# A four-stage transformer forward: weights split in pieces beside the first batch, returned rows summed inside the second attention, rows normalized by ScalarE

### Which function is being tuned?

```python
x = x + attn_a(layernorm(x))   # x: 8 batches x 512 rows x 128; causal, rotary, 16 heads, 4 kv heads, head size 64
x = x + moe(layernorm(x))      # 8 experts, top 2, hidden 512, exact gelu
x = x + attn_b(layernorm(x))   # full attention, 16 heads, 16 kv heads, head size 64
x = x + moe(layernorm(x))      # the same expert weights

q = rope(x @ Wq); k = rope(x @ Wk); v = x @ Wv           # attn_b: no rope
y = softmax(q @ k.T / 8, causal) @ v;  out = y @ Wo
g = top2(softmax(x @ Wg + bg)), normalized
moe = sum_e g_e * (gelu(x @ W1_e + b1_e) @ W2_e + b2_e)
```

### What does the change do?

- At the start only the first batch of x and the first quarter of the first attention's weights are loaded ahead of the first product. The other weights (in pieces of 512 columns, and the gate's) are loaded, split by ScalarE (wH) and by VectorE (wL) in slots of the four steps of batch 0 of the first attention. The rest of x is loaded by ScalarE's queue.
- After the first experts VectorE sums batch 0 alone; batch 1 is summed after the first step of the second attention's run-in, and batches 2 to 7 (12 calls, xC) in the steps of its batch 0. Each batch has a place of its own for returned rows; there were four places.
- Rows are normalized by ScalarE (act_rows), for the attention (LX) and for the routing (rN); VectorE did both. Mean and variance come from bn_aggr, the inverse root from GpSimd. The normalized rows are transposed in f32 (four transposes; there were eight in f16) and split out of PSUM, high half by ScalarE (XH), low half by VectorE (XL).
- In the second attention VectorE casts exp's result to f16 in one of four units; it was two of four. In the others ScalarE computes the exp a second time into f16.
- The strings of both attentions are ordered anew; those of the second are shown.
- A wait on a count known to be positive is issued directly.

```diff
 def second_attention():
 
-    pe = ("S m00 V0 M1 X m01|S X m02|S X|V1 S m03 X Y0 m10|S X|rT TX S X m11|P0 S X|m12 Y1 m13 S X|"
-          "rG P1 S X rP|S X W0 m20 W1 W2|S m21 M0 W3 X|S X m22 P2|m23 S X|m30 S X m31|S m32 X|P3 S X m33")
-    act = "E U0 N1|rH E|E U1|E|K0 E|E H0|E XH|K1 E H1|E|E|N0 E|E|E H2|E|E H3|E"
-    dve = ("m00 D R Z0 rC|m01 R m02|LX R m03 rD|R Z1|D XK rK R m10|m11 R|L0 m12 R XL|m13 R|rA D L1 R|"
-           "rE rF m20 rB R|m21 R WA ST m22|R|D m23 R m30|L2 R m31|rS m32 R|L3 m33 R rN")
-    pool = "R|R rL|R|R|R rX|R|R|R rY|R|rY R|rV R|R|rY R|R|rR rV rX R|R rX"
-    return Attention("b", False, False, GROUP, 4, 2, pe, act, dve, pool, (), (1, 3), ())
+    pe = ("S m00 X V0 m01|M1 S X|S X|m02 Y0 V1 S X|rT m03 TX S X|m10 S m11 X Y1|P0 m12 S X m13|S m20 X P1 m21|"
+          "S rG rP X|S X M0|S W0 W1 W2 X|W3 m22 S X|S P2 m23 X|m30 S X|S m31 m32 X|P3 S X m33")
+    act = "E U0|N1 E|rH E K0|U1 E|XH E|E H0|E K1|E H1|E|E N0|E|E|E H2 LX|E|E rN H3|E"
+    dve = ("m00 rC Z0 m01 xC D R|R rD|R m02 rK m03|XL Z1 R m10 m11|D R m12|L0 R m13|R m20|R|D R m21|"
+           "rA rE R L1 xC rB rF|R WA|ST R m22 rS m23|m30 L2 D R|R m31|m32 R L3|R m33 xS xC")
+    pool = "R xR|rL R|R|R|R|rY R rX|R|R|R rY|rY R|R|R rR|R|R|rV rX R|R rX rV"
+    return Attention("b", False, False, GROUP, 4, 2, pe, act, dve, pool, (), (1,), ())
...
+def act_rows(act, m, rows, b):
+
+    for t in range(NT):
+        n = b * NT + t
+        last = act.activation(rows[:, t, :], m.x[:, n * D:(n + 1) * D], ACT.Identity, bias=m.shift[:, n:n + 1],
+                              scale=m.rstd[:, n:n + 1])
+    return last
...
+def act_x_high(act, m, s, b):
+    act.wait_ge(s.x_turned, b + 1)
+    act.activation(m.xt[:, 0, :], m.tr32[:, :], ACT.Copy).then_inc(s.x_high, 1)
...
-def dve_keep_x(dve, m, s, b):
-    wait(dve, s.x_turned, b + 1)
-    dve.tensor_copy(m.xt[:, :, :], m.tr16[:, :].rearrange("p (x q) -> p x q", x=2)).then_inc(s.x_kept, 1)
+def pieces():
+
+    return [(name, at, PIECE) for name, wide in (("b", 3072), ("w1", EXPERTS * HIDDEN), ("w2", EXPERTS * HIDDEN))
+            for at in range(0, wide, PIECE)] + [("wg", 0, EXPERTS)]
...
+def piece_high(act, m, s, i):
+    if i < len(pieces()):
+        name, at, wide = pieces()[i]
+        if name == "wg":
+            wait(act, s.setup.loaded, 16 * LOADS)
+        else:
+            wait(act, s.setup.piece_loaded[i % 3], 16 * (i // 3 + 1))
+        act.activation(m.split[name][:, 0, at:at + wide], m.piece(i), ACT.Copy, scale=WSCALE)\
+           .then_inc(s.setup.weights_high, 1)
+
+
+def piece_low(dve, m, s, i):
+    if i < len(pieces()):
+        name, at, wide = pieces()[i]
+        dve.wait_ge(s.setup.weights_high, FIRST_WEIGHTS + i + 1)
+        dve.scalar_tensor_tensor(out=m.split[name][:, 1, at:at + wide], in0=m.piece(i), scalar=WSCALE,
+                                 in1=m.split[name][:, 0, at:at + wide], op0=ALU.mult, op1=ALU.subtract)\
+           .then_inc(s.setup.weights_low, 1)
+
+
+def load_piece(sp, m, s, i):
+
+    if i < len(pieces()) and pieces()[i][0] != "wg":
+        name, at, wide = pieces()[i]
+        wait(sp, s.setup.weights_low, FIRST_WEIGHTS + max(i - 2, 0))
+        sp.dma_start(m.piece(i), s.setup.weights[name][:, at:at + wide]).then_inc(s.setup.piece_loaded[i % 3], 16)
...
+def dve_see(dve, m, s, b):
+
+    dve_stats(dve, m, b).then_inc(s.x_seen, 1)
+    dve.wait_ge(s.x_seen, b + 1)
+    dve_moments(dve, m, slice(b * NT, (b + 1) * NT)).then_inc(s.moments, 1)
+
+
+def pool_scale_next(pool, m, s, b):
+    pool.wait_ge(s.moments, b + 1)
+    pool_scale(pool, m, slice(b * NT, (b + 1) * NT), s.scaled, 3 * b)
+
+
+def dve_x_low(dve, m, s, b):
+    dve.wait_ge(s.x_high, b + 1)
+    dve.tensor_tensor(m.xt[:, 1, :], m.tr32[:, :], m.xt[:, 0, :], ALU.subtract).then_inc(s.x_kept, 1)
+
+
+def dve_moments(dve, m, tiles):
+
+    for n in range(tiles.start, tiles.stop):
+        last = dve.bn_aggr(m.moments[:, n, :], m.bn[:, n * BN:(n + 1) * BN])
+    return last
+
+
+def pool_scale(pool, m, tiles, done, before):
+
+    rstd, mean, var = m.rstd[:, tiles], m.moments[:, tiles, 0], m.moments[:, tiles, 1]
+    pool.tensor_scalar(m.shift[:, tiles], mean, -1.0, None, ALU.mult)
+    pool.tensor_scalar(rstd, var, EPS, None, ALU.add).then_inc(done, 1)
+    pool.wait_ge(done, before + 1)
+    pool.tensor_tensor(rstd, rstd, m.power[:, 0:tiles.stop - tiles.start], ALU.pow).then_inc(done, 1)
+    wait(pool, done, before + 2)
+    pool.tensor_tensor(m.shift[:, tiles], m.shift[:, tiles], rstd, ALU.mult).then_inc(done, 1)
...
+            elif task == "xC" and main and st.b == 0:
+                combine(dve, m, s.before, *divmod(TOP * EARLY + 3 * st.g + combined, TOP))
+                combined += 1
+            elif task == "xS" and main and st.g == 0 and not st.is_last_batch():
+                if a.name == "a":
+                    dve.wait_ge(s.setup.x_rest, 16)
+                else:
+                    wait(dve, s.before.x_added, TOP * (st.b + 2))
+                dve_see(dve, m, s, st.b + 1)
...
+def load_back(eng, m, s, b):
+
+    rows = m.returned[0:TOP * TOKENS, :].rearrange("(k n p) d -> p k n d", k=TOP, p=P)
+    for k in range(TOP):
+        eng.dma_start(m.back[b][:, k, :, :], rows[:, k, b * NT:(b + 1) * NT, :]).then_inc(s.blocks.back[b], 16)
+
+
+def wait_all_sent(eng, s):
     for block in range(BLOCKS - UNROLL, BLOCKS):
-        wait_sent(sp, s, block)
-    rows = m.returned[0:TOP * TOKENS, :].rearrange("(k n p) d -> p k n d", k=TOP, p=P)
-    for b in range(B):
-
-        wait(sp, s.x_added, TOP * (b - RETURNS + 1))
-        for k in range(TOP):
-            sp.dma_start(m.back[:, b % RETURNS, k, :, :], rows[:, k, b * NT:(b + 1) * NT, :])\
-              .then_inc(s.blocks.back[b % RETURNS], 16)
-
-
-def combine_dve(dve, m, s, stats):
-
-    dve.wait_ge(s.counted, TABLE + GATES + 1)
-    for b in range(B):
-        dve.wait_ge(s.blocks.back[b % RETURNS], 16 * TOP * (b // RETURNS + 1 + s.turn * B // RETURNS))
-        for k in range(TOP):
-            if k:
-
-                dve.wait_ge(s.x_added, TOP * b + 1)
-            for t in range(NT):
-                n = b * NT + t
-                x = m.x[:, n * D:(n + 1) * D]
-                last = dve.scalar_tensor_tensor(out=x, in0=m.back[:, b % RETURNS, k, t, :],
-                                                scalar=m.gate[:, k, n:n + 1], in1=x, op0=ALU.mult, op1=ALU.add)
-            last.then_inc(s.x_added, 1)
-        if stats:
-            dve.wait_ge(s.x_added, TOP * (b + 1))
-            last = dve_stats(dve, m, b)
-    if stats:
-        last.then_inc(s.stats, 1)
...
+        wait_sent(eng, s, block)
...
+def combine(dve, m, s, b, k):
+
+    if k:
+        dve.wait_ge(s.x_added, TOP * b + 1)
+    else:
+        dve.wait_ge(s.blocks.back[b], 16 * TOP * (s.turn + 1))
+    for t in range(NT):
+        n = b * NT + t
+        x = m.x[:, n * D:(n + 1) * D]
+        last = dve.scalar_tensor_tensor(out=x, in0=m.back[b][:, k, t, :], scalar=m.gate[:, k, n:n + 1], in1=x,
+                                        op0=ALU.mult, op1=ALU.add)
+    last.then_inc(s.x_added, 1)
...
-            sp.dma_start(m.x[:, :].rearrange("p (n d) -> p n d", d=D), x.rearrange("(n p) d -> p n d", p=P))\
-              .then_inc(g.x_loaded, 16)
-            for name, src in zip(weights, (a_w, b_w, w1, w2, wg)):
-                sp.dma_start(stage[name], src).then_inc(loaded_weights[name], 16)
-            sp.dma_start(m.cos[:, :], cos).then_inc(g.loaded, 16)
-            sp.dma_start(m.sin[:, :], sin).then_inc(g.loaded, 16)
...
+            first = a.columns
+            sp.dma_start(m.x[:, 0:NT * D].rearrange("p (n d) -> p n d", d=D),
+                         x[0:T, :].rearrange("(n p) d -> p n d", p=P)).then_inc(g.x_first, 16)
+            sp.dma_start(stage[:, 0:first], a_w[:, 0:first]).then_inc(g.a_first, 16)
+            sp.dma_start(m.cos[:, :], cos).then_inc(g.turns, 16)
+            sp.dma_start(m.sin[:, :], sin).then_inc(g.turns, 16)
+            sp.dma_start(stage[:, first:], a_w[:, first:]).then_inc(g.a_rest, 16)
...
+                if k == 0:
+                    act_start(act, m, attention["a"][1])
+            act.dma_start(m.x[:, NT * D:].rearrange("p (n d) -> p n d", d=D),
+                          x[T:, :].rearrange("(n p) d -> p n d", p=P)).then_inc(g.x_rest, 16)
+            act.dma_start(m.wo["a"][:, :, :], a_wo).then_inc(g.loaded, 16)
+            act.dma_start(m.wg_f[:, :], wg).then_inc(g.loaded, 16)
+            act.dma_start(m.bg[:, :], bg.partition_broadcast(P)).then_inc(g.loaded, 16)
+            act.dma_start(m.b1[:, :], b1).then_inc(g.loaded, 16)
+            act.dma_start(m.b2[:, :], b2.partition_broadcast(P)).then_inc(g.loaded, 16)
+            act.dma_start(m.wo["b"][:, :, :], b_wo).then_inc(g.loaded, 16)
...
-                    combine_dve(dve, m, s, stats=(n + 1 < len(phases)))
+                    dve.wait_ge(s.counted, TABLE + GATES + 1)
+                    for b in range(B if k else 1):
```

(102 more changed lines are left out.)

213 lines of the change are left out of this document (84 added, 129 removed).

### What does the profiler show before the change?

The page is one execution under the profiler, slowest core; times in us unless marked ns, Lnnn a source line. Parts: engine busy times, 40 slices in busy tenths (PEclk is TensorE's granted clock), DMA queues, the critical chain, the costliest instruction groups (busy, mean ns, idle before and its releaser), DMA issues.

```text
span 2079.0 us, 57278 instructions
## 1 busy us (share of the span) xinstructions
PE 1720.0 (83%) x20832; PEld 1218.7 (59%) x20832; DVE 1688.5 (81%) x3744; ACT 1324.2 (64%) x2884; POOL 1424.1 (68%) x1469
## 2 busy tenths in 40 slices
PE   0898889888988887497399999999999999983893
PEld 0466666666666665496156656565656565653793
DVE  5787887979787873587798898989898989894686
ACT  3586766667676754496178676767676767671793
POOL 1586868787777865367078687878777777784473
PEclk9999999999999998799599999999999999997897
DMA  5221212122221220332333232322222322212234
GB/s 220 58 49 48 57 46 54 45 57 52 50 54 47 61 50 19 79 95 91 90 76 73 56 76 56 77 59 73 64 71 61 77 64 70 70 40 46 79 96 150
DMA packets 164034, 143.26 MB, mean 69 GB/s; under 512 B 23664, under 2 KB 157040, under 8 KB 163248
## 3 DMA queue, kind: packets, MB, share of 16 engines
q1 hardware_dynamic: 154672, 120.92, 22.8%
q0 software_dynamic: 9088, 18.70, 2.6%
HBM read 30.12 MB, written 23.15 MB: 26 GB/s over the span
## 4 chain that ended last, share of the span: by engine, by line
PE 41%; DVE 35%; POOL 9%; issue 6%; DMA 3%; ACT 3%; SPq 2%; DVEq 0%; POOLq 0%; ACTq 0%
DVE maxes L661 10%; PE pj L378 6%; POOL pl L600 5%; DVE ph L588 4%; PE mx L274 4%; PE st L332 3%; PE st L333 3%; PE pv L1245 3%; PE pj L232 2%; PE pv L356 2%; PE pv L359 2%; PE pv L361 2%; DVE y L612 2%; DVE xn L554 2%; POOL slots_in L967 2%
## 5 line engine op out<-in xcount | busy, mean ns | idle before, releaser
L600 POOL TENSOR_TENSOR pl<-pf,ph 128x512 f16<-128x512 f32 (+3 forms) x1024 | 984.4, 980 | 358.8 <-ACT ph L460 203.9
L458 ACT ACTIVATE pf<-st 128x512 f32<-128x512 f32 (+3 forms) x1024 | 526.5, 516 | 247.9 <-PE st L336 153.4
L661 DVE TENSOR_REDUCE maxes<-mx 128x1 f16<-128x512 f32 (+3 forms) x1024 | 574.1, 582 | 96.7 <-PE mx L277 58.8
L356 PE MATMUL pv<-vb,ph 128*128 128x66 f16 x3328 | 412.7, 194 | 18.1 <-POOL pl L600 16.7
L359 PE MATMUL pv<-vb,ph 128*128 128x64 f16 x3328 | 411.2, 194 | 0.0
L361 PE MATMUL pv<-vb,pl 128*128 128x66 f16 x3328 | 409.4, 193 | 0.0
L274 PE MATMUL mx<-kt,turned 128*128 128x512 f16 (+3 forms) x1024 | 341.9, 344 | 78.8 <-DVE maxes L661 77.5
L356 PEld LDWEIGHTS pv<-vb,ph 128*128 128x128 f16 x3328 | 313.6, 97 | 126.4 <-POOL pl L600 52.6
L460 ACT ACTIVATE ph<-st 128x512 f16<-128x512 f32 (+3 forms) x768 | 376.4, 490 | 0.0
L332 PE MATMUL st<-turned,kt 128*128 128x512 f16 (+3 forms) x1024 | 351.2, 343 | 12.9 <-DMA turned<-rows 11.5
L333 PE MATMUL st<-turned,kt 65*128 65x512 f16 (+3 forms) x1024 | 353.1, 345 | 0.0
(11 more groups left out here) (210 smaller groups left out, 3862.6 us busy)
## 6 DMA issues: line engine op xcount, KB each, us to landing
turned<-eh SPq DMA_DIRECT2D x256, 128.0 KB, 2.4
kt<-eh SPq DMA_DIRECT2D x320, 64.0 KB
turned<-el SPq DMA_DIRECT2D x256, 64.0 KB, 2.0
kt<-el SPq DMA_DIRECT2D x160, 64.0 KB
send<-slots_in SPq DMA_DIRECT2D x78, 129.0 KB
yt<-returned SPq DMA_DIRECT2D x32, 256.0 KB, 3.5
send<-send SPq DMA_DIRECT2D x16, 256.0 KB, 2.6
returned<-ob,to POOLq DMA_INDIRECT x156
```

Of the source, the lines that this page charges most:

```text
L356: pe.matmul(m.pv[:, h % 2, qt, :], m.ph[:, r, q], v[:, kc, hv, 0:VW], start=first, stop=False, skip_group_check=True)
L458: last = act.activation(m.pf[:, r, q0:T], m.st[:, u % 2, q0:T], ACT.Exp, scale=HD ** -0.5)
L600: eng.tensor_tensor(m.pl[:, r, q0:T], m.pf[:, r, q0:T], m.ph[:, r, q0:T], ALU.subtract)\
L661: dve.tensor_reduce(m.maxes[:, h // 2, qt, h % 2:h % 2 + 1], m.mx[:, k % 2, 0:(qt + 1) * P if a.causal else T], AX.X, ALU.max).then_inc(s. ...
```

### How fast was the old version?

| what | value |
|---|---|
| time, median of three runs (lowest, highest) | 2080.74 us (2078.62, 2081.72) |
| time of the profiled execution, its span | 2081.04 us, 2079.0 us |
| mean granted TensorE clock | 0.947 of full |
| TensorE (PE) busy | 1720.0 us, 83% |
| VectorE (DVE) busy | 1688.5 us, 81% |
| GpSimd (POOL) busy | 1424.1 us, 68% |
| ScalarE (ACT) busy | 1324.2 us, 64% |
| chain that ended last | PE 41%, DVE 35%, POOL 9%, issue 6% |

### Did it help?

Faster: a run takes 5.4% less time than it did.

The kernel after takes 1968.24 us (median of four runs, 1965.97 to 1972.04). The kernel before took 2081.23 us beside it. The ratio is 0.9456, interval 0.9434 to 0.9479: 113 us less. The forecast was 1985 us, with a range of 1940 to 2035.

A forecast was written before the change was run, and what follows sets the result against it. Bounds: loading at the start, VectorE alone between first experts and second attention, VectorE pacing inside the second attention. Savings of 20, 12, 45, 16 and 3 make 96 us, so 1985 us, range 1940 to 2035.

The forecast's parts named there:

- The second attention: Steps of the second attention: casts and normalizing leave VectorE, about 4 us of a step's 26; minus 45 us.
- The first attention: Steps of the first attention: VectorE loses about 1.5 us a step and was not alone in pacing; minus 16 us.
- The start: Kernel start: loading less first puts the first projection near 20 us, 29 us earlier; splitting pieces costs some; net minus 20.
- The give-back: First batch: splitting 22 pieces costs VectorE about 15 us, of which 9 us were expected on the path.
- The handover: First experts to second attention: summing one batch instead of eight, minus 22 us; about 10 come back; net minus 12.
- The shorter tails of the routing: End of the routing: its tails get shorter, minus 3 us.

### Why the prediction held in sum, and where its terms missed

**The main cause.** The kernel became 113 us faster, and about 84 of it (35.0 in the first attention, 48.5 in the second, both after batch 0) come from shorter steps. What shortened them is that small work between SBUF tiles, the second cast of exp's result and the normalizing of rows, left VectorE. The number that shows it: with the second f16 cast of exp's result and the normalizing of rows put back on VectorE, and all else of the change kept, the kernel took 2113.9 us instead of 1968.2. With the cast alone back it took 2075.1 us, with the normalizing alone back 2023.3 us. These losses hold for the new order of tasks; in the kernel before, with its own order, taking the one cast off VectorE gave 32 of the 113 us (2048.0 against 2080.1). The remaining gain is 20.5 us at the start, where weights are now split beside batch 0, and 9.8 us from the end of the first attention to the output of batch 0 of the second. The forecast's sum was 96 us less; the 17 that it was short are mostly its term for the first attention, which was 19 too small, and the other terms' misses (3.5, 0.5, 0.7 and 5.7 us) partly cancel.

**The second attention, forecast minus 45 us, with VectorE as the pacing engine and ScalarE and TensorE binding afterwards: near in size, right in part.** The 45 were 1.4 us on each of 32 steps, batch 0's four among them; for the 28 steps behind batch 0 that makes 39, and those gained 48.5. The step after was forecast at 24.8 us and is 25.2 (101.0 us for four). The step before, put at about 26 us, was 26.9 (645.3 us for 24), so the steady step lost 1.6 us and not 1.4. VectorE's busy time fell from 24.7 to 21.3 us a step and TensorE is now busy 97% of the time, its draining counted. ScalarE does not bind: it is busy 20.7 us of the step, 82%, where about 22 had been forecast. The reason for VectorE's part was only half right. I counted a cast as load on a nearly full engine. It is also a link: ScalarE's exp, the cast, GpSimd's subtraction and TensorE's mix follow one another. With the second cast back a batch took 114.3 us instead of 101.0 while VectorE was busy 77% of the time. With a cast in the same place that nobody waits for, a batch took 106.4 us. So, as a rough estimate, the time it holds VectorE explains at most 5.4 us a batch, and being a link goes with the other 7.9. The granted clock has a share in the latter, 0.98 with the second cast back and 1.00 in the two other kernels. In the kernel before, with its old order of tasks, the same removal of one cast gave 4.6 of the 6.6 us a batch that the whole change gives.

**The order of tasks.** The forecast gave it no term, and by itself it has none that is a gain. With both kinds of work back on VectorE the new order took 116.1 us a batch in the second attention, where the old order took 107.5. With one cast and the normalizing on VectorE it took 104.7 us, the old order 102.9 (granted clock 0.99 and 1.00). So no run shows that the new order gains, and whether it does with the rows on ScalarE too is open. For the first attention the order was not undone by itself.

**The first attention, forecast minus 16 us: too small, it was minus 35.0.** This is the term that was mis-sized. I took VectorE to lose about 1.5 us a step, which it did (19.7 to 18.1 us busy), and supposed that a third of it would count, as VectorE "was not alone in pacing". The steady step fell by 1.2 us (23.7 to 22.6), three quarters of what left VectorE. Here too the forecast counted batch 0: for the 28 steps behind it 14 us were forecast, against 35.0. With the normalizing back on VectorE a batch took 93.9 us instead of 90.2; the kernel before took 95.0. So the eight normalizing instructions alone are 3.6 of the 4.8 us a batch. Their price was not what was wrong. It had been read as 0.648 us each from the second attention; in the first the four for the attention took 1.003 us and the four for the routing 0.382, together 30.4 us in six batches or 0.63 us each. The wrong part was the third. A small share of the 4.8 us is the granted clock, 0.97 before and 0.99 after: batches without a fall of the clock took 93.7 us before and 89.3 to 89.6 after.

**The start, forecast minus 20 us net: measured minus 20.5, by luck, out of two misses that cancel.** The first projection came at 12.1 us, not near 20, so the gain there was 36.7 us instead of 29. The give-back until the output of batch 0 was 16.2 us instead of 9. The low halves of the 22 pieces and of the gate's weights held VectorE for 23.4 us, not 15, at about 1.0 us a piece. Split ahead of the steps, with GpSimd idle, a piece took 0.69 us. With all pieces split ahead of the steps through the same buffers the kernel took 1996.1 us, 27.9 more.

**The handover, forecast minus 12 us net: close, it was minus 11.3.** From the last returned rows to the first projection it takes 17.0 us instead of 35.1, so 18.1 us less where 22 were forecast. Batch 0 of the second attention, which now sums six batches, became 6.8 us longer where each later batch became 6.6 shorter. The 56 summing instructions that moved into the run-in and that batch took VectorE 31.4 us; their three groups have means of 0.53, 0.65 and 0.80 us. In the kernel before, in rows by themselves and with GpSimd idle, they took 0.35 us on average, a little overlapped (18.1 us of VectorE's time for 64). I had counted 17 us for them. No run here undid this part alone, so its worth is read from the two traces only.

**The shorter tails of the routing, forecast minus 3 us: wrong, these stretches are 2.7 us longer.** From the last output of the first attention to the first projection of the second, less the handover, it takes 160.8 us instead of 159.3. The second experts and the last sum take 1.2 us more. The chain of that stretch shows nearly the same steps as before: GpSimd's power takes 1.06 us (1.05 before), and normalizing four tiles on ScalarE takes 1.65 us, where VectorE needed 1.12.

**What the stretched instructions share.** VectorE's reads of PSUM hardly vary: a maximum over 512 columns took 0.681 to 0.684 us on average in every kernel, and never more than 0.70. Its instructions from SBUF to SBUF were stretched when GpSimd worked: with the second cast back the cast took 0.41 us at the least and 3.19 us at most, and one that began while GpSimd was in two subtractions lasted 2.03 us and ended 0.29 us after them. All 57 casts of that kernel that took more than 0.6 us ended 0.28 to 0.30 us after an instruction of GpSimd. The normalizing on ScalarE took 0.477 to 0.513 us each, all 128 of them in the kernel after. The Trainium skill, "SBUF — State Buffer", section "SBUF: two separate sides", says that GpSimd and a VectorE instruction in a two-port mode take one shared pair of ports as an exclusive lock, that the one that starts first keeps it for the whole instruction, that a VectorE instruction with two SBUF inputs meets it too against a GpSimd instruction that reads SBUF, and that ScalarE does not wait there. The trace agrees in both directions. By that rule the cast of 2.03 us would take its own 0.41 us and the 1.74 that GpSimd had left, an estimate of 2.15. And GpSimd is drawn out as well: its subtraction of 512 columns, 1.16 us in the median of every kernel, took more than 1.25 us 75 times in 640 with the second cast back, with a cast under way at the start of 68 of them, against 17 times in the kernel after.

### What carries over to other kernels?

Where GpSimd is busy most of the time, price a VectorE instruction between SBUF tiles by its mean in that very stretch, not by its shortest or by another stage's. It is a good candidate to move to ScalarE, even at a longer time of its own. Ask of each such instruction whether it is a link in a chain between engines: then it costs more than its time on the engine, and a busy share of 77% is no sign that it is free. An order of tasks chosen along with one division of work can lose with another (8.6 us a batch here), so judge the two together, and run the new division in the old order too.

### What did the runs show of the hardware that I had not expected?

- VectorE can be kept waiting across more than one GpSimd instruction. In the run with the second cast back, a cast begun at 1302.71 us ended only at 1304.74, after two subtractions in a row (1302.19 to 1304.45). The longest cast of that run took 3.19 us against 0.41 at the least.
- A short VectorE cast can hold GpSimd up too. A cast of 0.42 us that began 0.06 us before GpSimd's subtraction went with a subtraction of 1.37 us instead of 1.16, and the longest subtraction took 1.60 us.
- Issuing is work: ScalarE's queue needed 12.7 us (927.18 to 939.90) for twelve transfers of 256 KB, from 0.47 to 1.73 us each, and the normalizing behind them waited.
- Adding VectorE work that nobody waits for cost less than its length: sixteen spare casts of 0.915 us, 14.6 us a batch, made a batch 5.4 us longer. The other casts of that kernel became shorter meanwhile, 0.52 us on average instead of 0.80, so VectorE's busy time rose by only 8.3 us a batch.
